# An LSTM layer's bias in four rows of its own, and the steps' small tiles inside a shared buffer

### What does this kernel compute?

```python
# layer 0, with weights W_f, W_i, W_h and biases b_f, b_i, b_h
f = sigmoid(x @ W_f.T + b_f); i = sigmoid(x @ W_i.T + b_i)
fn = f / (f + i + 1e-8); inn = i / (f + i + 1e-8)
new = inn * (x @ W_h.T + b_h)
lc = cumsum(log(fn + 1e-8), axis=1)
hidden = cumsum(exp(lc[:, -1:] - shifted(lc)) * new, axis=1) + exp(lc) * cond[:, None, :]
x = x + hidden
# layer 1: LSTM with h0 = cond, c0 = 0
xW = x @ Wx + b                       # b has 4 * 512 values, one set of 512 for each gate
for t in range(2048):
    a = xW[:, t] + h @ Wh
    i, f, o = sigmoid(a[:, :512]), sigmoid(a[:, 512:1024]), sigmoid(a[:, 1024:1536])
    g = tanh(a[:, 1536:])
    c = f * c + i * g
    h = o * tanh(c)
x = x + hs
```

### Which lines change?

The bias is loaded at the start, on ScalarE's queue, into `bias_rows` [4, 512], one gate in each row, where nothing else lies. The matmul that adds it contracts over four rows: its stationary operand `pick_gate[:, g, :]` is one in row g and zero elsewhere, in place of a single row of ones. GpSimd builds `pick_gate` from the identity by one copy. Four small tiles of the steps, `pre`, `gc`, `uv` and `tanh_c`, which were tensors of their own, now lie in `work` behind `h_cols`, where layer 0's transposed weights were.

```diff
-        ones = sb("ones", [1, P], F32)
+        bias_rows = sb("bias_rows", [GATES, D], F32)
+        pick_gate = sb("pick_gate", [GATES, GATES, P], F32)
...
-        bias_row = small8[0:1, :]
...
-        pre = sb("pre", [P, NK, GATES * BATCH], F32)
-        gc = sb("gc", [P, NK, (GATES + 1) * BATCH], F32)
-        uv = sb("uv", [P, NK, 2 * BATCH], F32)
-        tanh_c = sb("tanh_c", [P, NK, BATCH], F32)
+        pre = work[:, 5120:5152].rearrange("p (k c) -> p k c", k=NK)
+        gc = work[:, 5152:5192].rearrange("p (k c) -> p k c", k=NK)
+        uv = work[:, 5192:5208].rearrange("p (k c) -> p k c", k=NK)
+        tanh_c = work[:, 5208:5216].rearrange("p (k b) -> p k b", k=NK)
...
             sp.wait_ge(x1_pool, (BATCH + 1) * (NK - 1))
             sp.wait_ge(x1_last, BATCH)
-            sp.dma_start(bias_row, b1.rearrange("(o n) -> o n", o=1)).then_inc(bias_in, 16)
             sp.wait_ge(state_zero, 1)
...
-            pool.memset(ones[:, :], 1.0).then_inc(consts, 1)
-            pool.wait_ge(consts, 3)
+            pool.wait_ge(consts, 2)
...
-            pool.wait_ge(consts, 4)
+            pool.wait_ge(consts, 3)
+            pool.tensor_copy(pick_gate[:, :, :], identf[0:GATES, 0:GATES].unsqueeze(2).broadcast_to([GATES, GATES, P]))\
+                .then_inc(consts, 1)
...
+            act.dma_start(bias_rows[:, :], b1.rearrange("(g n) -> g n", g=GATES)).then_inc(bias_in, 16)
...
             for g in range(GATES):
-                pe.matmul(ps8[:, XW_BANK[g], :], ones[:, :], bias_row[:, g * D:(g + 1) * D], start=True, stop=False)
+                pe.matmul(ps8[:, XW_BANK[g], :], pick_gate[:, g, :], bias_rows[:, :], start=True, stop=False)
...
-                    pe.matmul(into, ones[:, :], bias_row[:, at:at + XW_COLS], start=False, stop=True)\
+                    pe.matmul(into, pick_gate[:, g, :], bias_rows[:, half * XW_COLS:(half + 1) * XW_COLS],
+                              start=False, stop=True)\
                         .then_inc(xw_product, 1)
```

### Where does the old version spend its time?

One profiled execution on the slowest core, in us unless ns is written; L12 is line 12 of the kernel. 1 busy time (PEld: TensorE's weight loads), 2 busy tenths in 40 slices (PEclk: granted clock), 3 DMA queues, 4 the chain that ended last, 5 costly groups with the idle time before them and its releaser, 6 DMA issues.

```text
span 7751.9 us, 478139 instructions
## 1 busy us (share of the span) xinstructions
PE 5547.4 (72%) x206857; PEld 4361.2 (56%) x206857; DVE 5876.0 (76%) x43694; ACT 2754.9 (36%) x18896; POOL 62.6 (1%) x38
## 2 busy tenths in 40 slices
PE   8866777776667777667777676677766677776666
PEld 4345555555555555555555555555555555555555
DVE  7977777777777777777777777777777777777777
ACT  2123333333333333333333333333333333333333
POOL 0100000000000000000000000000000000000000
PEclk9989999999999999999999999999999999999999
DMA  2000000000000000000000000000000000000000
GB/s 82 0 28 8 9 6 8 9 7 8 9 9 6 9 8 7 8 9 6 8 9 7 9 9 9 6 8 9 7 9 9 9 6 8 9 7 8 9 8 7
DMA packets 83020, 78.19 MB, mean 10 GB/s; under 512 B 69941, under 2 KB 69961, under 8 KB 79689
## 3 DMA queue, kind: packets, MB, share of 16 engines
q1 hardware_dynamic: 80674, 45.63, 2.2%
q10 hardware_dynamic: 40, 0.01, 0.0%
HBM read 19.94 MB, written 8.39 MB: 4 GB/s over the span
## 4 chain that ended last, share of the span: by engine, by line
DVE 52%; PE 44%; issue 3%; DMA 0%; ACT 0%; SPq 0%; DVEq 0%; ACTq 0%
PE ps L702 35%; DVE work L533 21%; DVE pre L537 8%; DVE gc L546 7%; DVE uv L542 5%; PE ps L661 4%; DVE work L561 3%; DVE work L557 2%; PE ps L615 2%; DVE work L550 2%; PE ps L650 1%; DVE pair_a L465 1%; PE ps L670 0%; DMA work<-in_x_dram 0%; DVE work L489 0%
## 5 line engine op out<-in xcount | busy, mean ns | idle before, releaser
L702 PE MATMUL ps<-wh_parts,work 128*32 128x256 f16 (+1 forms) x196608 | 4029.1, 238 | 1961.0 <-DVE work L561 1954.2
L702 PEld LDWEIGHTS ps<-wh_parts,work 128*32 128x32 f16 x196608 | 3565.9, 97 | 2674.1 <-DVE work L561 2541.0
L533 DVE STREAM_TRANSPOSE work<-ps 128x128 f32<-128x128 f32 (+1 forms) x6144 | 1985.1, 349 | 1617.6 <-PE ps L702 1616.9
L374 ACT ACTIVATE gc<-pre 128x6 f32<-128x6 f32 (+1 forms) x6144 | 1252.8, 204 | 4482.2 <-DVE pre L537 4482.2
L382 ACT ACTIVATE tanh_c<-gc 128x2 f32<-128x2 f32 (+1 forms) x6144 | 1219.5, 198 | 103.6 <-DVE gc L546 24.4
L561 DVE SCALAR_TENSOR_TENSOR work<-work 128x2 f16<-128x2 f32 (+1 forms) x6144 | 979.1, 159 | 70.8
L546 DVE SCALAR_TENSOR_TENSOR gc<-uv 128x2 f32<-128x2 f32 (+1 forms) x6144 | 961.7, 157 | 70.8
L557 DVE TENSOR_TENSOR work<-gc,tanh_c 128x2 f32<-128x2 f32 (+1 forms) x6144 | 974.6, 159 | 31.8 <-PE ps L670 24.0
L378 ACT ACTIVATE gc<-pre 128x2 f32<-128x2 f32 (+1 forms) x6144 | 963.0, 188 | 0.0
L550 DVE SCALAR_TENSOR_TENSOR work<-gc,tanh_c 128x2 f16<-128x2 f32 (+1 forms) x6144 | 961.5, 156 | 1.2
L542 DVE SCALAR_TENSOR_TENSOR uv<-gc 128x4 f32<-128x4 f32 (+1 forms) x6144 | 920.6, 150 | 0.0
(11 more groups left out here) (73 smaller groups left out, 840.4 us busy)
## 6 DMA issues: line engine op xcount, KB each, us to landing
work<-xT SPq DMA_DIRECT2D x66, 256.0 KB, 3.0
work<-in_x_dram SPq DMA_DIRECT2D x8, 1024.0 KB, 5.5
out_dram<-work SPq DMA_DIRECT2D x64, 128.0 KB, 2.3
wx_sb<-in_L_cond_Wh_dram SPq DMA_DIRECT2D x1, 4096.0 KB, 14.9
wx_sb<-in_L_cond_Wx_dram SPq DMA_DIRECT2D x4, 1024.0 KB, 4.9
wh_parts<-in_L_cond_W_f_dram SPq DMA_DIRECT2D x1, 1024.0 KB, 5.5
wh_parts<-in_L_cond_W_i_dram SPq DMA_DIRECT2D x1, 1024.0 KB, 7.9
wh_parts<-in_L_cond_W_h_dram SPq DMA_DIRECT2D x1, 1024.0 KB, 10.1
```

The lines of the kernel that those rows point to most:

```text
L374: act.activation(gc[:, lo:hi, 0:6], pre[:, lo:hi, 0:6], ACT.Tanh, scale=unscale_half)\
L533: ins = dve.transpose(turned_gates[:, lo * P:lo * P + cols], ps8[:, g, 0:cols])
L702: ins = pe.matmul(ps8[32 * j:32 * j + 32, g, 0:(hi - lo) * P], h_cols[:, k, t % INJECT, :], whm_of[:, k, part, j, lo:hi, :], start=False, ...
```

### What were the times without the change?

| | before |
|---|---|
| time, median of 3 runs | 7763.98 us |
| profiled execution: its time, its span | 7754.1 us, 7751.9 us |
| PE busy | 5547.4 us (72%) |
| DVE busy | 5876.0 us (76%) |
| ACT busy | 2754.9 us (36%) |
| the step's matmuls, L702 | 4029.1 us, 238 ns each |
| the bias matmuls in the steps, L652 | 177.7 us, 426 ns each |
| a quarter of Wx, 1 MB, issue to landing | 4.9 us |
| a group of x, 256 KB, issue to landing | 3.0 us |
| chain that ended last, by engine | DVE 52%, PE 44%, issue 3% |

### Did it help?

Run time stayed within half a per cent, down by 0.15%.

| | before | after |
|---|---|---|
| time, median of 22 runs each | 7759.76 us | 7748.15 us |
| ratio of the times, 95% interval | | 0.9985 (0.9978 to 0.9992) |
| profiled execution: its time, its span | 7754.1, 7751.9 us | 7746.56, 7744.4 us |

The change takes 11.6 us away, 0.15% of the time, and the interval leaves out 1. The three runs whose median was 7763.98 us are among the 22 of the kernel before. The following fence is the timeline of the kernel after, between the layers; it answers the earlier trace rows line by line. Columns: start, length in us, engine, line, operation, tiles, and in brackets the idle time before it and what ended it.

The account below looks back on a forecast made before the run. TensorE was taken to bound between the layers, with Wx's load as its next wait. Between gains of 15.5 and 9 to 10 us it took 12 us, steps unchanged: 7752 us, range 7744 to 7764.

Parts of the forecast that it names:

- TensorE can begin with the last read of layer 0's products, 19 us earlier: Between the layers: with the bias loaded from the start, TensorE begins at 436.1 us instead of 455.1.
- Those 19 us do not reach the end: Between the layers: the load of Wx waits for VectorE until 457.4 us; its first quarter lands at 463.2.
- 3.5 us were forecast: Between the layers, before x @ Wx: TensorE would be idle for 3.5 us.
- 27.8 were forecast: Start of x @ Wx: first quarter of Wx lands at 463.2 us, counted from layer 0's last read at 435.4.
- the stage gains 15.5 us: Between the layers: x @ Wx takes 13.8 us from 463.2, ending at 477.0, if the clock stays at 2.4 GHz.
- If the idle gap lowers the clock: x @ Wx between the layers: a clock lowered by idleness adds some 6 us, leaving a gain of 9 to 10 us.
- The 6 us: Extra time forecast for x @ Wx between the layers if TensorE's idleness before it lowers the clock.
- two cases, 15.5 and 9 to 10: Gain between the layers in us: 15.5 if the clock stays at 2.4 GHz, 9 to 10 if it falls.
- The steps do not move: LSTM steps: nothing should move; the four-row bias matmul lies within 0.88 us and more of waiting for VectorE.
- Slower, had the new addresses cost each step 15 ns: All 2048 steps: 15 ns each from new addresses adds 31 us, giving 7783 us; slower overall had chance 0.07.

### Why was the prediction right?

The main cause, shown: the bias is there before TensorE needs it, so TensorE no longer waits 34.89 us for a transfer that could start only after layer 0's last row was finished. The stage between the layers, from VectorE's last read of layer 0's products (L471, after the change L472) to the first LSTM step's matmuls, fell with it from 58.86 to 46.11 us. The early load in four rows of its own, with the steps' small tiles left as they were, took 11.6 us off (ratio 0.9984, 0.9975 to 0.9993). The full change with only the load put back behind layer 0 gave nothing (0.9999, 0.9990 to 1.0008), and moving the small tiles alone gave nothing (1.0003, 0.9994 to 1.0012). The kernel after was forecast at 7752 us, 12 us less than the 7763.98 us of the first three runs; over 22 runs each the median fell by 11.6 us, from 7759.76 to 7748.15 us.

Point by point:

- TensorE can begin with the last read of layer 0's products, 19 us earlier. Right: it began 0.8 us after that read started, where before it had waited 34.89 us for the bias and began 455.08 - 435.38 = 19.7 us after it.
- Those 19 us do not reach the end, since the load of Wx, the input weights of layer 1, takes over as the limit: it waits for VectorE's first quarter of the float16 halves and for the zeroed state. Right. A wait of 5.04 us for Wx stands in the new trace, where 3.5 us were forecast. The first quarter landed 5.5 us after its issue instead of 4.9, and TensorE started on it 28.8 us after L472's start, where 27.8 were forecast (463.2 - 435.4). The rest of the longer wait is that h0 @ Wh took 15.80 us instead of 16.60.
- From there TensorE bounds again and, at the upper clock, the stage gains 15.5 us. The sum was right but for two terms, and the clock did not stay: the stage gained 12.75 us. The difference is 1.7 us of clock and 1.0 us of later landing: 15.5 - 1.7 - 1.0 = 12.8.
- If the idle gap lowers the clock, x @ Wx takes some 6 us more, and the gain is 9 to 10 us. This term was mis-sized. The clock fell, but the products took 15.61 us against 13.90, 1.7 us more. The 6 us came with no row to them; half of the 12 us of work at half rate that stand at the start of the stage before, behind 35 us of idleness, would give them, while here the slow spell held 3.3 us of work. The forecast of 12 us lay between two cases, 15.5 and 9 to 10, and the true case lay there too, so that the number came this close is partly luck.
- The steps do not move. Right: the bias matmul stays at 426 ns and its weight load at 182 ns with four rows as with one, both inside TensorE's wait for VectorE. The Trainium skill says in "TensorE: Matmul & The Clock Gate", section "LDWEIGHTS (loading the stationary operand)", that a weight load costs by its columns and not by the rows of the contraction; by that rule, the trace agrees, 182 ns for one row and for four of the same 128 columns.
- Slower, had the new addresses cost each step 15 ns: did not happen. With the moved tiles alone the interval ends 9 us above the time before, under 5 ns for each of the 2048 steps.

How the 1.7 us arise is read from the busy time by stretch of the kernel after, 1 us at a time (PE, PEld, DVE, ACT, POOL, granted clock, DMA share, GB/s):

```profile
460.00:461.00 1.00, 0.00 (x0) 0.00 (x0) 1.00 (x2) 0.00 (x0) 0.00 (x0) 1.00 0.97 393
461.00:462.00 1.00, 0.06 (x1) 0.09 (x1) 1.00 (x3) 0.00 (x0) 0.00 (x0) 0.91 0.99 385
462.00:463.00 1.00, 1.00 (x2) 0.48 (x3) 1.00 (x2) 0.00 (x0) 0.00 (x0) 0.50 1.03 434
...
464.00:465.00 1.00, 1.00 (x2) 0.45 (x2) 0.00 (x0) 0.00 (x0) 0.00 (x0) 0.50 0.92 385
465.00:466.00 1.00, 1.00 (x3) 0.38 (x2) 0.00 (x0) 0.00 (x0) 0.00 (x0) 0.88 1.00 418
```

TensorE's work had ended at 456.9 us. The clock was still 1.00, that is 2.4 GHz, at 461 us and fell to 0.50, 1.2 GHz, only as the products began; it was back soon after 465 us. Some 3.4 us at half rate lose half of themselves, 1.7 us. With six more matmuls in the gap, which add nothing to the output, the clock stayed at 1.00 and the products took 13.90 us, which shows that the gap had lowered it. That kernel's stage was still only 0.68 us shorter, 45.43 us, as TensorE came to Wx 1.0 us later in it.

### What carries over to other kernels?

A small transfer whose target lies in a buffer that an earlier stage still uses inherits the whole end of that stage: here 8 KB of bias held TensorE back by 19 us (it began 19.7 us after the last read of the products instead of 0.8). Before adding up what an earlier start brings, look for the next wait behind it, which in this kernel, with the clock that it lowered, kept about 6 of the 18.9 us by which TensorE began earlier: 18.9 - 12.75. A change that only makes room (here the moved tiles) can be tested apart from the one that it makes room for. Its own price was below what the timing tells here (ratio 1.0003, 0.9994 to 1.0012).

### What did the runs show of the hardware that was not expected?

In these traces the length of an idle gap does not fix how long TensorE then works at half rate. The first fence is from the kernel before, which had been idle for 34.89 us, the second from the kernel after, idle for 15.99 us (same columns as above):

```profile
455.00:467.00 12.00, 11.92 (x14) 4.67 (x15) 10.30 (x21) 0.80 (x2) 0.00 (x0) 0.50 0.10 23
```

```profile
444.00:445.00 1.00, 1.00 (x3) 0.39 (x2) 1.00 (x1) 0.00 (x0) 0.00 (x0) 0.62 0.00 0
```

Before the change some 12.4 us of work ran at 0.50. After it, TensorE began at 433.97 us and the clock rose between 444 and 445 us, after 10.8 us of work; behind the same 15.99 us of idleness it was 12.8 us with the bias alone changed and 13.0 us with the gap filled. Behind the gap of 5.04 us it was 3.3 us, and behind the shorter gap of 3.78 us, with the bias alone changed, 5.6 us, where x @ Wx took 16.74 us and lost 2.8 us instead of 1.7. The Trainium skill calls the number of slow matmuls "run-variable" in "TensorE: Matmul & The Clock Gate", section "What's actually happening"; the traces agree that it varies, from 3.3 to 13.0 us of work here.

The same clock makes the steps of one execution differ from those of another. After the change the spans of the groups of 64 steps, between the starts of their output transfers, lie between 225.8 and 228.2 us, and before between 225.9 and 228.0 (without the last, which is shorter, at 214 and 215 us). At each turn of the loop TensorE idles 3.8 us for nothing that the profile shows. Two such turns of the kernel after, by its timeline, in a group of 226.1 us and in one of 228.1:

```profile
5471.13 1.08 PE L663 MATMUL ps<-work,pick 128*32 128x256 f32 x24 [3.80 <-issue]
5472.01 1.37 PE L704 MATMUL ps<-wh_parts,work 128*32 128x256 f16 x53
5473.98 0.80 PE L704 MATMUL ps<-wh_parts,work 128*32 128x128 f16 x43 [0.60 <-issue]
...
5016.14 1.93 PE L663 MATMUL ps<-work,pick 128*32 128x256 f32 x24 [3.83 <-issue]
5017.85 3.64 PE L704 MATMUL ps<-wh_parts,work 128*32 128x256 f16 x96
```

And the busy time by stretch around them:

```profile
5470.00:5475.00 5.00, 3.28 (x122) 2.84 (x123) 1.02 (x5) 0.16 (x2) 0.00 (x0) 1.00 0.03 8
...
5017.00:5022.00 5.00, 5.00 (x118) 4.39 (x111) 1.36 (x7) 0.41 (x3) 0.00 (x0) 0.50 0.03 7
```

The gap is the same, but in the second turn the clock has fallen to 0.50, and the matmuls that put x @ Wx + b into the step (L663) and the step's own take 1.93 and 3.64 us in place of 1.08 and about 2.8.

All the turns can be sorted this way, by the granted clock from 20 us before the end of each group to 5 us after it. Its mean there takes three values, of which these are one example each, in groups of 227.9, 226.8 and 225.8 us:

```profile
926.19:951.19 25.00, 18.17 (x587) 14.81 (x578) 14.49 (x112) 6.91 (x48) 0.00 (x0) 0.86 0.12 28
1152.98:1177.98 25.00, 17.97 (x623) 14.80 (x624) 14.90 (x118) 7.73 (x51) 0.00 (x0) 0.93 0.12 28
...
2740.75:2765.75 25.00, 16.94 (x623) 14.10 (x624) 15.99 (x129) 8.52 (x56) 0.00 (x0) 1.00 0.12 28
```

In both traces together, the 14 groups at 1.00 last 225.8 to 226.4 us, the 38 at 0.93 last 226.3 to 227.3, and the 8 at 0.86 last 227.8 to 228.2. Of these 8 the kernel after has six and the kernel before two. That is most of what lets the two profiled executions drift together: the change led by 15.0 us at the first step (494.24 against 479.28) and by 7.5 us at the end (7751.9 against 7744.4), and the 30 groups take 8.7 us more in the kernel after (6808.6 against 6799.9), of which the different counts of such turns, at the mean span of each kind, make 6.3. It is not the change that does it: with the bias alone changed and the tiles where they were, the 30 groups take 6811.7 us, six of them at 0.86, and with the whole change but the bias loaded late 6806.8, five of them. Which turns fall to the lower level differs by execution; what decides it stays open.
